# A graph attention layer on eight cores: rows weighted out of five PSUM banks, roots and quarter tables on GpSimd

### Which function is being tuned?

```python
h = jnp.maximum(_layernorm(x, axis=-1), 0.0)
# _L0_gnn_ref(h, adj, ...):
h = (x @ W.T).reshape(n, H, D)
s_src = jnp.einsum('nhd,hd->nh', h, a_src)
s_dst = jnp.einsum('nhd,hd->nh', h, a_dst)
attn = s_src[:, None, :] + s_dst[None, :, :]
attn = attn + adj_matrix[:, :, None] * We[:, 0] + be
attn = jnp.where((adj_matrix > 0)[:, :, None], attn, -jnp.inf)
attn = jax.nn.softmax(jax.nn.leaky_relu(attn, 0.2), axis=1)
h_out = jnp.einsum('ijh,jhd->ihd', attn, h).reshape(n, H * D)
return h_out + x @ Wr.T + br          # and x is added to this
```

### Which lines change?

Rows of the projection stay in five PSUM banks (`projA`), and VectorE multiplies them by their weights straight into `hs`; ScalarE takes the exponential of a third group of eight logit columns (the source-side logits times `w_kap`, made by the matmul) directly into `hs`. The plain rows are no longer stored; `exact_pass` makes them again. Roots (as powers of -0.5, in groups of four tiles), quarter tables and their splits go to GpSimd, and so do the tables of stages 0 and 1 during the projection. The maximum over partitions is taken by a transpose, a reduction and a small matmul. Loads of the weights are issued by ScalarE. Cut to its core:

```diff
-HP_RING = 3
+PROJ_RING = 5
+LG = 3 * H
-ROOTS = [(0, 2), (2, 8), (8, 16), (16, 32), (32, 64)]
-ROOT_AT = (3, 9, 28)
-TABLES_AT = (4, 5, 6, 8, 9)
+ROOTS = [(0, 2), (2, 8)] + [(t, t + 4) for t in range(8, T, 4)]
+AHEAD = 12
+TABLE_STEPS = {26: (0, 0), 28: (0, 1), 30: (0, 2), 34: (0, 3), 38: (1, 0), 42: (1, 1), 46: (1, 2), 50: (1, 3)}
...
-        projB = [V[0][:, 0:2 * IB], V[0][:, 2 * IB:4 * IB]]
-        projA = [V[1][:, 0:2 * IB], V[1][:, 2 * IB:4 * IB]]
-        flip = [V[0][:, 4 * IB:], V[1][:, 4 * IB:]]
+        projA = [num_bank[:, :], V[0][:, 0:2 * IB], V[0][:, 2 * IB:4 * IB], V[0][:, 4 * IB:], V[1][:, 0:2 * IB]]
+        projB = den_bank[:, 0:C]
+        flip = [V[1][:, 2 * IB:4 * IB], V[1][:, 4 * IB:]]
...
 # SyncE
-            def store_batch(b):
-                sp.dma_start(plain_dram[rows, 0:C].rearrange("(t p) c -> p t c", p=P),
-                             hp[:, s * BT:(s + 1) * BT, 0:C]).then_inc(hp_stored[s], 16)
             def store_table(b):
-                sp.wait_ge(weighted, 2 * (b + 1))
+                sp.wait_ge(weighted, BT * (b + 1))
                 sp.dma_start(table_dram[rows, :].rearrange("(t p) c -> p t c", p=P), hs[:, k]).then_inc(hs_stored[k], 16)
...
 # GpSimd
-            def weigh(b):
...
-            def spread_ends():
-                gp.wait_ge(smax_ready, 1)
-                gp.partition_all_reduce(ends_all[:, :], ends[:, :], P, RMAX).then_inc(smax_spread, 1)
+            def root(g):
+                lo, hi = ROOTS[g]
+                gp.wait_ge(aggr_done, hi)
+                gp.tensor_scalar(nmr[:, lo:hi], mv[:, lo:hi, 1], EPS, 1.0, ALU.add, ALU.mult).then_inc(var_ready, 1)
+                gp.wait_ge(var_ready, g + 1)
+                gp.tensor_tensor(rstd[:, lo:hi], nmr[:, lo:hi], halves[:, 0:hi - lo], ALU.pow).then_inc(rstd_done, 1)
...
+            def quarter(g):        # the seven operations that VectorE had
+            def split(g):          # the five operations that VectorE had, out of q_full instead of the bank
...
+            for t in range(T):
+                for g, (lo, hi) in enumerate(ROOTS):
+                    if g >= 2 and hi == min(t + AHEAD, T) and t + AHEAD - 1 < T:
+                        root(g)
+                if 2 <= t + 2 < OT:
+                    with_residual(t + 2)
+                for g in range(NQ - 1):
+                    if t == (g + 1) * QT:
+                        quarter(g)
+                    if t == (g + 1) * QT + 5:
+                        split(g)
+                if t in TABLE_STEPS:
+                    tables(*TABLE_STEPS[t])
+            quarter(NQ - 1)
+            split(NQ - 1)
...
-            for u in range(1, NU):
+            for u in range(2, NU):
...
 # ScalarE
-            def keep_h(t):
-                nc.scalar.activation(hp[:, t % (HP_RING * BT), :], projA[t % 2][:, 0:C + 2 * H], ACT.Copy).then_inc(hp_ready, 1)
+            def weight(n):
+                b, i = n // 2, n % 2 * 2
+                act.wait_ge(lg_kept, 2 * n + 2)
...
+                if b >= 2 and i == 0:
+                    act.wait_ge(hs_stored[b % 2], 16 * (b // 2))
+                nc.scalar.activation(hs[:, b % 2, i:i + 2, C:].rearrange("p t (g x) -> p t g x", x=3)[:, :, :, 0:3:2],
+                                     logits[:, 2, 2 * n:2 * n + 2, :].rearrange("p t (x g) -> p t g x", x=2),
+                                     ACT.Exp).then_inc(g_ready, 1)
...
 # VectorE
             def rest(t):
-                kept = v.tensor_copy(logits[:, :, t, :],
-                                     hp[:, t % (HP_RING * BT), C:].rearrange("p (m h) -> p m h", m=2))
+                dve.wait_ge(proj_done, t + 1)
+                v.tensor_copy(logits[:, :, t, :],
+                              projA[t % PROJ_RING][:, C:C + LG].rearrange("p (m h) -> p m h", m=3)).then_inc(lg_kept, 1)
...
+            def keep_quarter(g):
...
+                v.tensor_copy(q_full[:, cols], turn_bank[:, cols]).then_inc(quarter_kept, 1)
+            def weigh(n):
+                b = n // 2
+                dve.wait_ge(g_ready, n + 1)
+                for t in (2 * n, 2 * n + 1):
+                    here = hs[:, b % 2, t % BT]
+                    g = here[:, C:].rearrange("p (g x) -> p x g", x=3)[:, 0:3:2, :]
+                    v.tensor_tensor(here[:, 0:C].rearrange("p (x g d) -> p x g d", x=2, d=D),
+                                    projA[t % PROJ_RING][:, 0:C].rearrange("p (x g d) -> p x g d", x=2, d=D),
+                                    g.unsqueeze(3).to_broadcast([P, 2, G, D]), ALU.mult).then_inc(weighted, 1)
...
+            for t in range(T):
+                rest(t)
+                if t % 2 and t > 2:
+                    weigh((t - 3) // 2)
+                for s in range(ahead, min(t + AHEAD, T)):
+                    stat(s)
...
+            weigh(T // 2 - 1)
+            quarter_ends(NQ - 1)
...
 # TensorE
             def project(t):
                 pe.wait_ge(hnT_ready, t + 1)
-                if t >= 2:
-                    pe.wait_ge(hp_ready, t - 1)
+                if t >= PROJ_RING:
+                    pe.wait_ge(weighted, t - PROJ_RING + 1)
...
-            pe.wait_ge(hp_ready, T)
-            pe.wait_ge(rest_ready, T)
+            pe.wait_ge(weighted, T)
             clear(...)
+            keep_warm(2 * WARM)
+            pe.wait_ge(smax_ready, 1)
+            pe.wait_ge(quarter_kept, NQ - 1)
+            nc.tensor.transpose(turn_bank[0:4 * H, 0:P], ends[:, :], eye[:, :]).then_inc(range_turned, 1)
...
 # before the first score VectorE takes the maximum (top_ends), TensorE spreads it, VectorE copies it (spread_ends)
```

More of the change, by code:

```diff
@@ L128, in gat_layer @@
         col_dram = nc.dram_tensor("col_dram", [3, T, H, P], BF16).ap()
+        halves = sb("halves", [P, 8])
+        tops = sb("tops", [P, 1])
+        tops_row = sb("tops_row", [P, P])
+        by_group = sb("by_group", [P, G])
         ps = sb("ps", [P, 2, H, WIDE])
@@ L238, in gat_layer @@
         turn_bank = den_bank
-        projB = [V[0][:, 0:2 * IB], V[0][:, 2 * IB:4 * IB]]
-        projA = [V[1][:, 0:2 * IB], V[1][:, 2 * IB:4 * IB]]
-        flip = [V[0][:, 4 * IB:], V[1][:, 4 * IB:]]
+        projA = [num_bank[:, :], V[0][:, 0:2 * IB], V[0][:, 2 * IB:4 * IB], V[0][:, 4 * IB:], V[1][:, 0:2 * IB]]
+        projB = den_bank[:, 0:C]
+        flip = [V[1][:, 2 * IB:4 * IB], V[1][:, 4 * IB:]]
         consts_ready = sem("consts_ready")
+        halves_ready = sem("halves_ready")
+        wr_here = sem("wr_here")
+        lg_kept = sem("lg_kept")
+        rs_ready = sem("rs_ready")
+        range_turned = sem("range_turned")
+        range_topped = sem("range_topped")
+        range_step_top = sem("range_step_top")
+        w_ready = sem("w_ready")
+        quarter_kept = sem("quarter_kept")
+        range_back = sem("range_back")
+        remake_x = sem("remake_x")
+        remake_w = sem("remake_w")
+        remake_stat = sem("remake_stat")
+        remake_root = sem("remake_root")
+        remake_norm = sem("remake_norm")
+        remake_xn = sem("remake_xn")
+        remake_flip = sem("remake_flip")
+        remake_hnT = sem("remake_hnT")
+        remake_proj = sem("remake_proj")
+        remake_kept = sem("remake_kept")
+        remake_done = sem("remake_done")
         eye_zero = sem("eye_zero")
@@ L564, in with_residual @@
                 if t >= 4:
-                    gp.wait_ge(rest_ready, t - 3)
+                    gp.wait_ge(rs_ready, t - 3)
                 gp.tensor_tensor(xb[:, t % 4, :], xs[:, t, :], br_all[:, :], ALU.add).then_inc(xb_ready, 1)
-            def weigh(b):
[L570 to L580, removed]
@@ new lines, in over_heads @@
+            def over_heads(col, n):
+                return col[:, :].unsqueeze(1).to_broadcast([P, n, H])
+            def quarter(g):
+                tiles = slice(g * QT, (g + 1) * QT)
+                gp.wait_ge(lg_kept, (g + 1) * QT)
+                if g:
+                    gp.wait_ge(quarter_turned, g)
+                else:
+                    gp.tensor_tensor(q_row[:, :, :], logits[:, 1, tiles, :], over_heads(w_in, QT), ALU.mult)
+                gp.tensor_tensor(q_t[:, :, :], logits[:, 0, tiles, :], over_heads(be_all, QT), ALU.add)\
+                  .then_inc(quarter_step, 1)
+                gp.wait_ge(quarter_step, 2 * g + 1)
+                gp.tensor_tensor(q_beta[:, :, :], q_t[:, :, :], over_heads(w_in, QT), ALU.mult)
+                gp.tensor_tensor(over[:, tiles, :], q_t[:, :, :], over_heads(w_over, QT), ALU.mult).then_inc(quarter_step, 1)
+                gp.wait_ge(quarter_step, 2 * g + 2)
+                gp.tensor_copy(q_step[:, :, 0:1], q_beta[:, :, 0:1])
+                gp.tensor_tensor(q_step[:, :, 1:], q_beta[:, :, 1:], q_beta[:, :, 0:H - 1], ALU.subtract)\
+                  .then_inc(quarter_ready, 1)
@@ new lines, in split @@
+            def split(g):
+                cols = slice(0 if g == 0 else P, 2 * P)
+                bank = q_full[:, cols]
+                gp.wait_ge(quarter_kept, g + 1)
```

(146 more changed lines are left out.)

188 lines of the change are left out of this document (61 added, 127 removed).

### What did one profiled run look like?

One profiled execution on the slowest core, in us unless ns is written; L12 is line 12 of the kernel. 1 busy time (PEld: TensorE's weight loads), 2 busy tenths in 40 slices (PEclk: granted clock), 3 DMA queues, 4 the chain that ended last, 5 costly groups with the idle time before them and its releaser, 6 DMA issues.

```text
span 821.0 us, 24647 instructions; the slowest of 8 cores (810.2 to 821.0 us)
## 1 busy us (share of the span) xinstructions
PE 733.2 (89%) x10748; PEld 326.9 (40%) x10756; DVE 717.3 (87%) x811; ACT 659.0 (80%) x660; POOL 609.3 (74%) x365
## 2 busy tenths in 40 slices
PE   3786885179999999999999999999999999999995
PEld 2665762023343433333344333333433333344332
DVE  4688873199999999999999999999999999999991
ACT  2386872168999888889998888899989888999881
POOL 3134752569998977999997879999878899998700
PEclk7899999579999999999999999999999999999998
DMA  6979999224423342443343332533244434333200
GB/s 165 302 158 250 203 189 230 90 62 124 132 84 110 110 122 87 144 123 120 108 123 110 113 113 90 166 116 108 86 113 131 120 108 126 109 112 106 84 28 18
DMA packets 111243, 102.52 MB, mean 125 GB/s; under 512 B 16152, under 2 KB 110360, under 8 KB 111128
## 3 DMA queue, kind: packets, MB, share of 16 engines
q1 hardware_dynamic: 111128, 100.87, 44.1%
HBM read 80.77 MB, written 20.09 MB: 123 GB/s over the span
## 4 chain that ended last, share of the span: by engine, by line
PE 45%; DVE 26%; POOL 15%; issue 5%; DMA 4%; ACT 3%; SPq 1%; DVEq 0%; POOLq 0%; ACTq 0%
DVE ps L1019 18%; PE den_bank L1270 17%; PE num_bank L1273 16%; PE v L1246 9%; POOL tbl L557 4%; POOL tbl L560 4%; DMA ps<-in_x_dram 3%; PE v L1190 2%; DVE ps L797 2%; POOL tbl L554 2%; DVE logits L861 2%; DMA table_dram<-stage 1%; ACT v L729 1%; POOL pen L543 1%; POOL pen L545 1%
## 5 line engine op out<-in xcount | busy, mean ns | idle before, releaser
L1019 DVE SCALAR_TENSOR_TENSOR ps<-v,tbl 128x1536 f32<-128x1536 f32 (+2 forms) x389 | 582.1, 1554 | 35.9 <-PE v L1246 18.0
L735 ACT ACTIVATE ps<-ps,shift 128x1536 f32<-128x1536 f32 (+1 forms) x384 | 537.1, 1429 | 80.5 <-DVE ps L1019 59.4
L1273 PE MATMUL num_bank<-ps,table 128*32 128x256 f32 x4096 | 260.4, 383 | 0.8 <-issue 0.8
L1270 PE MATMUL den_bank<-ps,table 128*2 128x256 f32 x4096 | 255.5, 379 | 0.0
L1246 PE MATMUL v<-drow,sel 27*128 27x256 bf16 x2048 | 152.2, 274 | 43.5 <-DVE ps L1019 29.1
L557 POOL TENSOR_TENSOR tbl<-pen,raw 128x1536 f32<-128x1536 f32 (+1 forms) x48 | 150.5, 3135 | 3.8
L560 POOL TENSOR_TENSOR tbl<-tbl,pen 128x1536 f32<-128x1536 f32 (+1 forms) x48 | 149.8, 3122 | 3.7
L1273 PEld LDWEIGHTS num_bank<-ps,table 128*32 128x32 f32 x4096 | 113.8, 109 | 95.4 <-issue 38.9
L1270 PEld LDWEIGHTS den_bank<-ps,table 128*2 128x2 f32 x4096 | 88.1, 84 | 111.2 <-issue 38.6
L1246 PEld LDWEIGHTS v<-drow,sel 27*128 27x128 bf16 x2048 | 44.2, 92 | 207.1 <-issue 92.2
L554 POOL TENSOR_SCALAR tbl<-raw 128x1536 f32<-128x1536 f32 (+1 forms) x48 | 64.0, 1334 | 44.8 <-DVE ps L1019 41.9
(11 more groups left out here) (124 smaller groups left out, 262.2 us busy)
## 6 DMA issues: line engine op xcount, KB each, us to landing
table<-table_dram SPq DMA_DIRECT2D x128, 268.0 KB, 3.5
raw<-in_adj_dram SPq DMA_DIRECT2D x32, 768.0 KB, 4.8
table_dram<-stage SPq DMA_DIRECT2D x16, 536.0 KB, 7.9
plain_dram<-tbl SPq DMA_DIRECT2D x16, 512.0 KB, 8.5
raw<-in_adj_dram SPq DMA_DIRECT2D x16, 512.0 KB, 4.1
ps<-in_x_dram SPq DMA_DIRECT2D x3, 2048.0 KB, 22.3
sel<-col_dram SPq DMA_DIRECT2D x256, 6.0 KB
ps<-in_x_dram SPq DMA_DIRECT2D x1, 1024.0 KB, 18.6
```

The source lines that it names most:

```text
L735: nc.scalar.activation(here, here, ACT.Exp, bias=shift[:, m:m + 1], scale=scales[m]).then_inc(p_ready, 1)
L1019: ins = v.scalar_tensor_tensor(ps[:, u % 2, m, lo:hi], V[u % 2][:, lo:hi], 0.0, tbl[:, u % TBL_RING, bass.ds(which[m], 1), lo:hi].rearrang ...
L1270: ins = mm(DEN[g * D:g * D + 2, :], table[:, s, j, C + 3 * g + part:C + 3 * g + part + 2], p, start=False, stop=False, skip_group_check=True)
L1273: ins = mm(NUM[part][g * D:(g + 1) * D, :], table[:, s, j, m * D:(m + 1) * D], p, start=False, stop=False, skip_group_check=True)
```

### What were the times without the change?

| | us |
|---|---|
| time, median of 3 (824.3 to 825.68) | 824.46 |
| profiled execution, its own time | 822.76 |
| its span, slowest core | 821.0 |
| PE busy | 733.2 (89%) |
| DVE busy | 717.3 (87%) |
| ACT busy | 659.0 (80%) |
| POOL busy | 609.3 (74%) |

### What happened to the run time?

New time over old: 0.9718, so faster.

The changed kernel takes 802.01 us (median of 4, 799.67 to 804.71) against 825.07 us for the kernel before on the same chip: a ratio of 0.9718, 95% interval 0.9683 to 0.9754. It is 23 us faster, clear of noise, and 2 us above the range that was given.

A forecast was written before the change was run, and what follows sets the result against it. It took VectorE and TensorE, level at about 1.2 us a tile, to pace the projection once GpSimd's tail was gone. The fourth score 39 us earlier plus about 3 us for the split gave 824.5 - 42 = 782.5, range 772 to 800.

The forecast's parts named there:

- the tail between projection and scoring: Between projection and scoring: GpSimd's weighting, 12.05 us store wait, 7.84 us reduction and second pair of tables all disappear.
- some 8 us of stall: Early projection: the first table stores queue behind x, for which some 8 us of stall were allowed.
- 54 tiles at 1.25 us: Projection after about 10 tiles done by 45 us: the other 54 tiles at 1.25 us each end at 112 us.
- the 1.2 us of the engines: Projection: VectorE's work comes to about 1.2 us a tile, level with TensorE.
- 10 tiles by 45 us: Start of the projection: about 10 tiles are done by 45 us.
- the way to the slow side: Projection: two buffers, freed only by the store, hold tiles to 2 us; end 155 us, total 828 us; slower 0.04.
- The steady loop keeps its pace: Scoring loop behind the start: its pace stays unchanged, so the head start is kept to the end.
- the weighting out of PSUM: Projection, VectorE: one added weighting per tile costs 0.42 us, judged by the residual add out of PSUM.
- the split of the last quarter leaves VectorE: Early scoring: VectorE no longer splits the last quarter between scores, saving about 3 us more.
- 39 to the first score of stage 1: Start of scoring: the fourth score, first of stage 1, comes at 124 us against 163.3, 39 us earlier.
- the step from there to the first score: Projection's end to scoring: weighting, ends and first transposes take 5 us, from 112 us to a first score at 117.
- the next to the fourth score: First scores: three short scores and the shift bring the fourth score from 117 us to 124.

### Why the prediction missed

The forecast was faster, 783 us in a range of 772 to 800; the kernel took 802.01 us instead of 825.07.

**Main cause of the gain: right.** It said that the tail between projection and scoring goes: one GpSimd queue that weights, waits for a store, reduces over partitions and then makes tables on memory that the kept rows occupied. The first score of stage 1 moved from 163.3 to 141.4 us, 21.9 us, while the last projection ended only 2.8 us earlier (128.3 us before, 125.5 us after; the forecast took 127.4, the end of the last tile but one). No run takes out the tail alone. With only the reduction across partitions put back on GpSimd the changed kernel took 0.976 instead of 0.9718, 3 us and not clear of noise. With only the 8.4 MB of plain-row stores taken out, the kernel before took 0.9886 of its time, 9 us; its last projected tile came about 5 us earlier and its last weighting on GpSimd 11.7 us earlier, so much of that was gained inside the same tail and is no separate share of the 23 us. That the rest is the last weighting and 8.5 us of tables behind each other on GpSimd is read from the chain of the kernel before and was not run apart.

**The step that failed: "some 8 us of stall" for the table stores, and its place in the sum.** It counted only the queue behind x, ahead of 45 us, and the sum has no term for a stall behind that: 54 tiles at 1.25 us are 67.5 us, 2.7 us more than at the 1.2 us of the engines. The start was as forecast (10 tiles by 45 us); the stall came behind it. On the slowest core ScalarE stood idle for table stores for 12.9 us in seven waits, and three such stores, 10.0, 6.1 and 7.3 us from issue to landing, stand in the chain from 44.7 us on. The weighted rows go to two buffers of four tiles, ScalarE may not write a buffer's weights before its store has landed, and ScalarE also feeds TensorE, so a store that lands late stops everything. The prediction had this mechanism as the way to the slow side, at 4%; it was at work in part. With four buffers instead of two the kernel took 0.9608 of the time before, 9 us less than the changed kernel, the last weighting came at 119.7 us instead of 127.8, and ScalarE waited for no table store. The maximum over partitions started 9.8 us earlier on the slowest core; 1.4 of these are TensorE's clock, granted at 0.58 in one kernel and at 1.00 in the other, which no run ties firmly to the ring.

**"54 tiles at 1.25 us": too short, even without the ring.** With four buffers 11 tiles are done by 45 us and the 53 behind it take 73.1 us, 1.38 us each, 5.6 us more than the 67.5 of the sum. The chain shows VectorE's fills of the selectors, 2.7 and 2.0 us where others take 0.6, and GpSimd's roots behind its tables. VectorE's operations in that kernel:

```profile
73.31 2.76 DVE L958 CAST sel<-step_pick 128x1024 bf16<-128x1024 f32 x1
...
77.28 0.66 DVE L958 CAST sel<-step_pick 128x1024 bf16<-128x1024 f32 x1
```

GpSimd's beside the first:

```profile
73.16 2.35 POOL L583 TENSOR_TENSOR tbl<-pen,raw 128x1024 f32<-128x1024 f32 x1
```

No run moved these apart, so how the 5.6 us divide stays open.

**"The steady loop keeps its pace": right behind 190 us, wrong at its start.** 5.6 us were given back at stage 3. GpSimd stood idle for 15.5 us (127.8 to 143.3) at the split of the last quarter, which waits for a copy that VectorE makes behind its fourth score, and the tables of stage 2, which need nothing of that, stood behind the split. Moving them ahead of it brought the stretch with stage 3 back to the 25.4 us of the kernel before, but gained nothing in all (0.9722), because they then ran beside VectorE's work on the shift and stretched operations of 0.16 us to 2.2 us. With four buffers, and the tables ahead of the split but behind the shift, that stretch was 25.4 us instead of 31.0 on the slowest core, and the kernel took 0.9578, the lowest ratio of all, though not clear of the 0.9608 of four buffers alone.

**Right:** the weighting out of PSUM (0.42 us forecast, 416 ns measured), and that the split of the last quarter leaves VectorE (3 us forecast, 6.0 us found: the head start grew from 21.9 to 27.9 us).

The ledger, slowest core: forecast 42 us (39 to the first score of stage 1, 3 for the split). To that score it was 21.9 us. Of the missing 17, 10.2 came back with four buffers (131.2 against 141.4 us). The other 7 stand in that kernel: its last projection ends at 118.1 us against 112 (the tiles, 5.6, and rounding), the step from there to the first score takes 5.7 us against 5, and the next to the fourth score 7.3 against 7. Then 6.0 for the split, and 5.6 given back: 22.3 us.

### What carries over to other kernels?

When a copy into a wide ring is replaced by writing straight into a narrow one, compute the ring's round trip (store, wait, fill, at the store's latency under load, on the slowest core) before the busy times: here two buffers cost 9 us that two more, on memory idle at that time, gave back. One buffer of four tiles fills in about 4.7 us (an estimate, 4 times 1.17 us), while the stores took 5.9 us to land in the median and up to 10.0 us. When work moves to an in-order queue, look for what stands behind its waits, and for what its operations lie beside; an operation that is ready early can be worth nothing if it runs beside the short chain on which everybody waits.

### What did the runs show of the hardware?

- A reduction across partitions on GpSimd leaves a record of 0.45 us and takes about 14 us of the queue: 6.4 us without a record ahead of it and 7.9 us behind it in the kernel before, 6.6 and 6.9 in that kernel without its plain stores, 6.5 and 7.2 in the changed kernel that has it again. In the last one 1.9 of the 6.5 us lie before its input was ready, and one cast of 0.29 us ran ahead of the 7.2. The Trainium skill (GPSIMD Engine Reference, 2.1 Instruction dispatch) tells of about 6 us for loading code at the first call of a freshly loaded kernel, with no visible instruction; the gap ahead agrees with that, and the one behind is as long again.
- VectorE's casts, tensor_scalar and tensor_tensor out of SBUF stop beside GpSimd operations: operations of 0.16 us took 2.18 and 2.23 us and ended within 0.07 us of the GpSimd operation beside them, and a cast of 0.66 us took 2.76 us and ended at 76.07 us, 0.56 us behind a GpSimd operation that ended at 75.51. The score (scalar_tensor_tensor out of PSUM and SBUF) keeps its 1.75 us beside the same kind of GpSimd operation. By the Trainium skill (SBUF — State Buffer, SBUF: two separate sides) the two engines share a pair of ports, which one holds for a whole instruction while the other fully blocks, where VectorE works in a two-port mode or has two inputs in SBUF; the trace agrees.
- Table stores of 536 KB took 7.9 us (median, to 160 us) beside as many bytes of plain rows and 4.5 us without them, both in the kernel before.
- The same program's cores reached the scoring up to 11 us apart with two buffers and 4 us apart with four (VectorE's copy of the maxima).
